# One mask by keys, transposed on TensorE, and x in fewer transfers, in a two-layer decoder

**Profile.** The page is one execution under the profiler, slowest core; times in us unless marked ns, Lnnn a source line. Parts: engine busy times, 40 slices in busy tenths (PEclk is TensorE's granted clock), DMA queues, the critical chain, the costliest instruction groups (busy, mean ns, idle before and its releaser), DMA issues.

```text
span 1808.5 us, 40392 instructions
## 1 busy us (share of the span) xinstructions
PE 1513.0 (84%) x14189; PEld 835.0 (46%) x14189; DVE 1316.3 (73%) x2512; ACT 1221.6 (68%) x2572; POOL 1148.6 (64%) x1542
## 2 busy tenths in 40 slices
PE   4899999999989854437889999999999999898963
PEld 2345555555545432323444455545555445554452
DVE  3456667777667536568889999999999999986531
ACT  1356566666656535476778888888888888885553
POOL 0133334444444442178778999999999999975364
PEclk6699889999899865567999999999999999999897
DMA  2112211221122014243343343333334333331100
GB/s 66 56 46 62 67 55 58 67 64 49 52 61 64 31 59 175 93 144 123 104 140 107 109 135 111 109 117 98 125 102 136 106 105 114 98 117 28 36 18 9
DMA packets 135223, 154.48 MB, mean 85 GB/s; under 512 B 26865, under 2 KB 105329, under 8 KB 134769
## 3 DMA queue, kind: packets, MB, share of 16 engines
q1 hardware_dynamic: 135024, 151.90, 26.2%
HBM read 121.44 MB, written 30.41 MB: 84 GB/s over the span
## 4 chain that ended last, share of the span: by engine, by line
POOL 19%; PE 19%; issue 9%; DVE 7%; ACT 3%; DMA 1%; SPq 0%; POOLq 0%; ACTq 0%; DVEq 0%
POOL x_all L2414 6%; POOL dA L2433 4%; POOL rstd L2362 3%; PE banks L1611 3%; PE banks L1820 2%; PE banks L472 2%; DVE mxn L2262 2%; DVE banks L2204 2%; PE banks L1658 2%; PE banks L1685 2%; PE banks L1705 1%; DVE x_all L2213 1%; PE banks L1664 1%; PE banks L1687 1%; POOL ve L2361 1%
## 5 line engine op out<-in xcount | busy, mean ns | idle before, releaser
L1035 DVE TENSOR_REDUCE mxn<-banks 128x4 bf16<-128x1024 f32 (+1 forms) x192 | 230.3, 1220 | 140.8 <-PE banks L622 78.7
L2204 DVE TENSOR_TENSOR_SCAN banks<-banks,x_all 128x512 f32<-128x512 f32 x256 | 306.3, 1215 | 21.4 <-POOL x_all L2414 14.2
L2414 POOL TENSOR_TENSOR x_all<-bc,ug 128x1024 f32<-128x1024 f32 x128 | 301.2, 2359 | 24.4 <-DMA bc<-bc_dram 19.7
L1917 ACT ACTIVATE banks<-step,aneg 128x255 f32<-128x255 f32 x512 | 221.0, 466 | 0.4
L1157 POOL TENSOR_SCALAR_AFFINE_SELECT bc<-bc 128x512 f32<-128x512 f32 x128 | 82.0, 641 | 217.0 <-ACT bc L906 216.0
L2213 DVE TENSOR_TENSOR x_all<-banks,bc 128x512 f32<-128x512 f32 x256 | 168.5, 676 | 9.9 <-POOL dA L2433 7.0
L2433 POOL TENSOR_TENSOR dA<-x_all 128x512 f32<-128x512 f32 x128 | 164.3, 1284 | 15.6 <-DVE x_all L2213 12.0
L2262 DVE TENSOR_REDUCE mxn<-banks 128x4 bf16<-128x1024 f32 x128 | 152.3, 1216 | 19.7 <-PE banks L1664 19.1
L1611 PE MATMUL banks<-dA,weights 128*128 128x512 f32 x256 | 146.5, 660 | 18.3 <-POOL dA L2433 16.7
L1157 POOL TENSOR_SCALAR_AFFINE_SELECT pT<-pT 128x512 f32<-128x512 f32 x128 | 81.0, 641 | 125.7 <-ACT pT L906 124.1
L2045 ACT ACTIVATE pT<-banks 128x1024 f32<-128x1024 f32 x128 | 129.5, 1023 | 42.9 <-PE banks L1691 41.8
(11 more groups left out here) (321 smaller groups left out, 3828.9 us busy)
## 6 DMA issues: line engine op xcount, KB each, us to landing
bc<-bc_dram SPq DMA_DIRECT2D x128, 512.0 KB, 4.4
qks<-rows_dram SPq DMA_DIRECT2D x300, 64.0 KB, 2.5
rows_dram<-hl SPq DMA_DIRECT2D x32, 256.0 KB, 2.5
dA<-rows_dram SPq DMA_DIRECT2D x128, 64.0 KB, 2.3
h_dram<-bc SPq DMA_DIRECT2D x16, 384.0 KB, 2.3
hin<-h_dram SPq DMA_DIRECT2D x16, 384.0 KB, 3.1
rows_dram<-hin SPq DMA_DIRECT2D x32, 128.0 KB, 1.8
mask_dram<-biases SPq DMA_DIRECT2D x16, 256.0 KB, 2.2
```

The lines of the kernel that those rows point to most:

```text
L1035: done(reduce_(rows[:, :, at:at + n], double(u).rearrange("p j (g s) -> p j g s", g=n), AX_X, ALU.max, negate=True), evac, u)
L1917: last = act(states(u)[:, n, 1:S], step[b % 2][:, e, 1:S], ACT.Exp, scale=aneg[:, at:at + 1])
L2204: nc.vector.tensor_tensor_scan(h, h, bx[:, g % 2, 512 * e:512 * e + 512], 0.0, ALU.mult, ALU.add).then_inc(scan_done, 1)
L2414: gtt(bx[:, g % 2, :].rearrange("p (e n s) -> p e n s", e=2, n=2), bc[:, g % SLOTS, 0:2, :].unsqueeze(1).broadcast_to([128, 2, 2, S]), ug[ ...
```

**Starting point.**

- time, median of 3 (lowest to highest): 1804.33 us (1784.52 to 1815.26)
- profiled execution: time, span: 1810.23 us, 1808.5 us
- mean granted TensorE clock: 0.897
- busy: PE, DVE, ACT, POOL: 84%, 73%, 68%, 64%
- first stage, up to about 692 us: PE 191.84 of 200 us busy from 200 to 400 us
- second stage, 900 to 1200 us: PE 276.31, DVE 277.81, ACT 254.20, POOL 268.66 of 300 us busy
- chain that ended last: POOL 19%, PE 19%, issue 9%, DVE 7%, ACT 3%

**Task.**

```python
x = _layernorm(x + L0_attn(x))          # causal attention twice, a convolution between
x = _layernorm(x + L0_xattn(x, ctx))    # cross attention
x = _layernorm(x + L0_ffn(x))           # quantised: needs max |x| over all 16 batches
x = _layernorm(x + L1_attn(x))          # Mamba: scan over 256 steps, 16 states
x = _layernorm(x + L1_xattn(x, ctx, mask_1x1xSxS_fk0, mask_Bx1x1xS_ff1))
x = _layernorm(x + L1_ffn(x))

# in L1_xattn:
inv_mask = 1.0 - attention_mask * padding_mask      # (256,256) * (16,1,1,256)
scores = einsum('bhqd,bhkd->bhqk', q, k) / sqrt(8.0)
attn = softmax(scores + inv_mask * -1000000000.0)   # over k
```

**Modification.** Only the mask by keys is made (5 steps earlier) and stored, half the bytes. The maxima take it as the weights of a product with the identity, which transposes it: four products of 128 by 256 in place of two of 128 by 512. x of batches 2 to 15 comes in two transfers in place of five, the first behind the masks' inputs, the second ahead of the feed-forward weights, in steps 1 and 2. The loads of `ff_rows` go. Batches 12 to 15 are neither stored nor loaded: the second stage reads them in `x_all`; one of two buffers of products gets a tensor of its own for that.

```diff
+KEPT = 12
@@ buffers
-        biases = pair("biases", [128, 2, 2, S], BF16)
+        biases = pair("biases", [128, 2, S], BF16)
-        pr = both[:, 8 * S:16 * S].rearrange("p (k e n s) -> p k e n s", k=2, e=2, n=2)
+        pr = [sb("pr", [128, 2, 2, S]), both[:, 8 * S:12 * S].rearrange("p (e n s) -> p e n s", e=2, n=2)]
@@ x_loads
-            return 16 * (1 if b < 4 else 1 + (b - 1) // 3)
+            return 16 if b < 6 else 32
@@ first stage, GpSimd: masks
-                    settle(gtt(mtmp[:, :, :], mk, ff_of(b, 1).broadcast_to([128, 2, S]), ALU.mult))
                     if b >= 2:
                         eng.wait_ge(mask_stored[k], 16 * (b // 2))
-                    gts(biases[k][:, 0, :, :], mtmp[:, :, :], -1.0, PADNEG, ALU.add, ALU.mult).then_inc(mask_made[0], 1)
                     for kb in (0, 1):
-                        last = gts(biases[k][:, 1, kb, :], mkt[:, kb, :], fft[:, b, kb:kb + 1], -PADNEG, ALU.mult, ALU.add)
-                    last.then_inc(mask_made[1], 1)
+                        last = gts(biases[k][:, kb, :], mkt[:, kb, :], fft[:, b, kb:kb + 1], -PADNEG, ALU.mult, ALU.add)
+                    last.then_inc(mask_made[k], 1)
...
-                    on(b9, masks)
+                    on(b4, masks)
@@ first stage, SyncE
                     if k == 0:
+                        sp.dma_start(w1[:, NM:N2], pack2[:, NM:N2]).then_inc(rest_loaded, 16)
+                        sp.dma_start(x_all[:, 4:12, :], xv[:, 4:12, :]).then_inc(x_in, 16)
+                    else:
+                        sp.wait_ge(rest_loaded, 16)
+                        sp.wait_ge(x_in, 16)
+                        sp.dma_start(x_all[:, 12:2 * B, :], xv[:, 12:2 * B, :]).then_inc(x_in, 16)
                         sp.dma_start(w1[:, NA:N1], pack1[:, NA:N1]).then_inc(rest_loaded, 16)
...
-                    if 1 <= s < 6:
-                        load_x(s - 1)
-                    if 6 <= s < 11:
-                        load_rest(s - 6)
-                    if s == 15:
-                        load_rest(5)
-                    on(b10, store_x)
-                    on(b11, store_masks)
+                    if 1 <= s < 3:
+                        load_rest(s - 1)
+                    on(b5, store_masks)
+                    if s - 10 < KEPT:
+                        on(b10, store_x)
@@ second stage, TensorE: maxima
                     for k in (0, 1):
-                        mm(three(r[:, k, :], 2), identb, biases[b % 2][:, 0, qb:qb + 1, :].broadcast_to([128, 2, S]),
-                           start=True, stop=False, skip_group_check=True)
+                        for kb in (0, 1):
+                            mm(three(r[:, k, :], 2)[:, :, 128 * kb:128 * kb + 128],
+                               biases[b % 2][:, kb, 128 * qb:128 * qb + 128],
+                               identb.unsqueeze(1).broadcast_to([128, 2, 128]),
+                               start=True, stop=False, skip_group_check=True)
@@ second stage, VectorE: down
-                    if b > 0:
+                    if 0 < b < KEPT:
                         eng.wait_ge(x_loaded[b % 2], 16 * ((b + 1) // 2))
-                    done(tt(xs8[0][:, :, :], product, xl[:, b % 2, :, :], ALU.add), evac, u)
+                    base = xl[:, b % 2, :, :] if b < KEPT else x_all[:, 2 * b:2 * b + 2, :]
+                    done(tt(xs8[0][:, :, :], product, base, ALU.add), evac, u)
```

More of the change, by code:

```diff
@@ L69 @@
          ("g1", 128), ("b1", 128), ("g2", 128), ("b2", 128), ("g3", 128), ("b3", 128),
-         ("gam", 128), ("bet", 128), ("mk", 512), ("mkt", 512), ("fft", 2 * B)]
+         ("gam", 128), ("bet", 128), ("mkt", 512), ("fft", 2 * B)]
 PACKB = [("identb", 128), ("cm0", 512)]
@@ L84 @@
 OFF2, N2 = offsets(PACK2)
-NM = OFF2["mk"][0]
-FF = 12
+NM = OFF2["mkt"][0]
 OFFB, NB = offsets(PACKB)
@@ L154, with program @@
 UC = plan_steps(STEP, STEPS)
-def program(nc, x, ctx_in, ff_rows, pack1, pack2, packb, x_dram, h_dram, mask_dram, bc_dram, rows_dram, out):
+def program(nc, x, ctx_in, pack1, pack2, packb, x_dram, h_dram, mask_dram, bc_dram, rows_dram, out):
     stack = ExitStack()
@@ L164, in pair @@
             return [sb(f"{name}{lane}", shape, dt) for lane in (0, 1)]
-        w1 = sb("weights", [128, max(N1, N2)])
+        w1 = sb("weights", [128, max(N1, NM + 4 * S)])
         wb = sb("wb", [128, NB], BF16)
@@ L260, in program @@
         hf = sb("hf", [128, 4, S])
-        hf2 = w1[:, OFF2["mk"][0]:OFF2["mk"][0] + 4 * S].rearrange("p (t s) -> p t s", t=4)
+        hf2 = w1[:, NM:NM + 4 * S].rearrange("p (t s) -> p t s", t=4)
         both = x_all[:, :, :].rearrange("p a c -> p (a c)")
         bx = both[:, 0:8 * S].rearrange("p (k n) -> p k n", k=2)
-        pr = both[:, 8 * S:16 * S].rearrange("p (k e n s) -> p k e n s", k=2, e=2, n=2)
+        pr = [sb("pr", [128, 2, 2, S]), both[:, 8 * S:12 * S].rearrange("p (e n s) -> p e n s", e=2, n=2)]
         hst = [bc[:, k, 0:3, :] for k in (0, 1)]
@@ L392, in cb @@
             return wb[0:rows, at:at + n]
-        def ff_of(b, n):
-            at = N1 + S * (b % FF)
-            return w1[:, at:at + S * n].rearrange("p (b s) -> p b s", b=n)
         def three(ap, k):
@@ L1083, in weights @@
                     if part == 0:
-                        eng.wait_ge(rest_loaded, 16)
+                        eng.wait_ge(rest_loaded, 32)
                         for k, name in ((0, "wg"), (3, "wu")):
@@ L1158, in causal @@
                                             channel_multiplier=-1).then_inc(masked["ab".index(t)], 1)
-                mk, mkt = three(c2("mk"), 2), three(c2("mkt"), 2)
+                mkt = three(c2("mkt"), 2)
                 fft = c2("fft").rearrange("p (b k) -> p b k", b=B)
@@ L1167, in masks @@
                     if b == 0:
-                        eng.wait_ge(rest_loaded, 32)
+                        eng.wait_ge(rest_loaded, 16)
                         settle(gts(mkt, mkt, PADNEG, None, ALU.mult))
-                    eng.wait_ge(rest_loaded, 16 * (3 + b // 4))
-                    if b > 0:
-                        eng.wait_ge(mask_made[0], b)
-                    settle(gtt(mtmp[:, :, :], mk, ff_of(b, 1).broadcast_to([128, 2, S]), ALU.mult))
                     if b >= 2:
                         eng.wait_ge(mask_stored[k], 16 * (b // 2))
-                    gts(biases[k][:, 0, :, :], mtmp[:, :, :], -1.0, PADNEG, ALU.add, ALU.mult).then_inc(mask_made[0], 1)
                     for kb in (0, 1):
-                        last = gts(biases[k][:, 1, kb, :], mkt[:, kb, :], fft[:, b, kb:kb + 1], -PADNEG, ALU.mult, ALU.add)
-                    last.then_inc(mask_made[1], 1)
+                        last = gts(biases[k][:, kb, :], mkt[:, kb, :], fft[:, b, kb:kb + 1], -PADNEG, ALU.mult, ALU.add)
+                    last.then_inc(mask_made[k], 1)
                 def bias0(b):
@@ L1277, in _ @@
                 xv = x.rearrange("b (k p) c -> p (b k) c", p=128)
[L1279 to L1283, removed]
                 def load_rest(k):
-                    if k > 0:
-                        sp.wait_ge(rest_loaded, 16 * k)
                     if k == 0:
-                        sp.dma_start(w1[:, NA:N1], pack1[:, NA:N1]).then_inc(rest_loaded, 16)
[L1292 to L1298, removed]
+                        sp.dma_start(w1[:, NM:N2], pack2[:, NM:N2]).then_inc(rest_loaded, 16)
[4 more added lines that the diff above has]
+                        sp.dma_start(x_all[:, 12:2 * B, :], xv[:, 12:2 * B, :]).then_inc(x_in, 16)
+                        sp.dma_start(w1[:, NA:N1], pack1[:, NA:N1]).then_inc(rest_loaded, 16)
                 def store_x(b):
@@ L1305, in store_masks @@
                 def store_masks(b):
-                    sp.wait_ge(mask_made[0], b + 1)
-                    sp.wait_ge(mask_made[1], b + 1)
-                    sp.dma_start(mask_dram[b], flat(biases[b % 2])).then_inc(mask_stored[b % 2], 16)
+                    sp.wait_ge(mask_made[b % 2], b // 2 + 1)
+                    sp.dma_start(mask_dram[b], biases[b % 2].rearrange("p k s -> p (k s)")).then_inc(mask_stored[b % 2], 16)
                 for s in range(STEPS_A):
@@ L1319, in _ @@
                     on(b1, load_keys)
-                    if 1 <= s < 6:
-                        load_x(s - 1)
-                    if 6 <= s < 11:
-                        load_rest(s - 6)
-                    if s == 15:
-                        load_rest(5)
-                    on(b10, store_x)
-                    on(b11, store_masks)
+                    if 1 <= s < 3:
[3 more added lines that the diff above has]
+                        on(b10, store_x)
                 for k in (0, 1):
                     sp.wait_ge(mask_stored[k], 16 * (B // 2))
-                sp.wait_ge(x_stored, 16 * B)
+                sp.wait_ge(x_stored, 16 * KEPT)
         barrier()
@@ L1684, in pairs @@
                     for r, j, p in two:
-                        mm(r, identb, biases[b % 2][:, 1, :, :], start=True, stop=False, skip_group_check=True)
```

(17 more changed lines are left out.)

**After the run.** The changed kernel takes 1780.99 us (median of 20 runs, 1770.47 to 1795.12) against 1802.29 us before (20 runs, 1784.52 to 1815.26). Some executions fall in a slower state, the profiled one of the kernel before (1810.23 us) among them; the ratios leave such executions out and so need not be the quotients of the medians beside them. The profiled execution of the changed kernel took 1788.74 us; each of the two is about 8 us longer than its kernel's median.

A forecast was written before the change was run, and what follows sets the result against it. TensorE was taken to bound the first stage; in the second TensorE, VectorE and GpSimd are all busy about nine tenths. The sum +10 - 8 + 4 gave 6 us more, 1810 us, between 1783 and 1828 eight times in ten.

The forecast's parts named there:

- The smaller mask transfers and the missing loads of x lie off the path: Second stage: smaller mask transfers and missing loads of x were taken not to affect the time; no us counted.
- Nothing else fills TensorE there: Start: TensorE idles while queries of batches 0 and 1 wait behind more bytes; 12 us added, less 2 for later x loads.
- The end of the first stage: Between VectorE's last maximum of x and the second stage: about 7 us go, 1 more from GpSimd's freed queue.
- The transposed maxima: Second stage: 256 added weight loads of 96 ns, upper bound 24.6 us, most hidden behind products; 4 us counted.

**Why the prediction was wrong.**

The main cause of the 20 us is bytes taken out of SyncE's queue in the first stage: four loads of the mask rows of 512 KB each, and 128 of the 256 KB of each mask store. Put back into the changed kernel as transfers that nothing uses, they brought the ratio from 0.9888 back to 0.9990 (0.9961 to 1.0020), 1793.01 us against 1794.86 before. The loads alone brought it to 0.9941, the stores alone to 0.9928; the shares are not settled, since either interval reaches that of the changed kernel. The kernel before with the mask part alone changed (one mask per batch, transposed on TensorE, no loads of mask rows) reached 0.9902, 1777.79 us. That these bytes cost the time is shown; how they reach TensorE is shown only in part.

The steps of the prediction, one by one:

- **"The smaller mask transfers and the missing loads of x lie off the path": the step that failed.** The prediction put them at nothing, because it judged transfers by who needs what they bring, and nobody reads a mask until the second stage. But the queries of each batch, which TensorE needs next, are issued behind them in the same queue. In the profiled execution of the changed kernel TensorE waited 1.59 us for the queries of batch 14 with 256 KB of stores ahead of them, and with the bytes put back 3.00 us with 896 KB ahead. The Trainium skill's page "DMA: Bandwidth & Descriptors", section "Queues, rings and completion order", says that each DMA engine takes the descriptors of a ring in order; by that, a query load starts on each engine only behind what was issued before it, and the waits of 1.59 and 3.00 us agree. Over the ten kernels profiled here this wait was 1.19 to 2.89 us with 256 KB ahead and 2.59 to 3.85 us with 768 or 896 KB. The loads of mask rows, 2 MB in sum, did not appear in the prediction at all. (The missing loads of x in the second stage were not tried apart.)
- **The clock was left out.** It is where the gain shows in the two profiled executions: over the whole first stage TensorE did the same work in 594.1 us of busy time before, at a granted clock of 0.87, and in 567.0 us after, at 0.92, and stood idle 97.9 us before and 100.0 after. With the bytes put back it was busy for 578.4 us at 0.89. In the four profiled kernels with all the bytes (the two here and two variants of the kernel before) the busy time was 577.7 to 594.1 us, in the four with half the mask bytes and without the loads of mask rows 566.5 to 573.2. At batch 14 the low clock follows a wait: after the 3.00 us the granted clock was 0.50 in the windows from 504 to 516 us, and after the 1.59 us it was low for 3 to 4 us. The Trainium skill's page "TensorE: Matmul & The Clock Gate", section "HAM oscillation — how this bites in real kernels", tells of a kernel whose waits for DMA let the clock fall, so that the next block starts slow; this trace agrees at that place, with 0.50 after the wait. It is not so after every wait: one of 1.46 us with the bytes put back was followed by no fall, and one of 3.04 us in the changed kernel by about 5 us at 0.50.
- **"Nothing else fills TensorE there": the start.** The prediction held that the larger loads of x at the start delay the first two batches for good. The two waits for queries did grow, from 11.22 to 12.22 and from 1.92 to 9.54 us, 8.6 us in sum, two thirds of the 12.7 forecast (which counted 1,880 KB ahead of the second wait, where the two transfers are 1,280 and 560 KB). That the loss stays until the end is not borne out: the kernel before with the two large transfers of x alone began the first maxima of batch 1 at 58.27 us in place of 50.49 and still had a ratio of 1.0004 (0.9973 to 1.0034), where 8 us lost would be 1.004. Later waits for queries were shorter there (1.9 us from 100 to 300 us, against 4.6), which accounts for a third of it; the rest is open.
- **The end of the first stage came out in size.** Between the last maximum of x and the second stage 7.8 us became 1.4, 6.4 us less where 7 were forecast. The source was another in part: with one mask per batch made and stored late again 3.8 us were left, so the halved mask gives about 4 us of it and the earlier time 2.4, where the prediction named the earlier time and the stores of x that go.
- **The transposed maxima were priced too high.** 4 us were counted for 256 added weight loads. From the first mask product to the first score product it is 0.53 us before and after, and TensorE is busy in the second stage for 918.90 us before and 918.26 after.

Two explanations that the traces suggest do not hold. GpSimd waited 36.0 us for mask stores before, and from 290 to 600 us TensorE waited 5.8 us for the layer norm whose scale GpSimd makes next; but the changed kernel with the masks made and stored late again has 41.2 us of this wait and a ratio of 0.9906, and the kernel before with the store one step earlier has 6.1 us of it left and stays at 0.9991; TensorE then waits longer for the queries (9.8 us from 290 to 600 us against 5.7). Nor is it mainly GpSimd's halved work: that work was still halved when the bytes were put back and the time returned, and the interval there leaves it at most 0.4%.

What stays open: the profiled executions show a longer wait and the low clock behind it at batch 14, but the 18 us that the bytes cost are not added up wait by wait, since executions of one kernel spread as widely as that. In sum the waits for loads of queries from 60 to 600 us were 12.9 us before, 16.4 after and 14.2 with the bytes put back, so they do not carry the gain; why the clock was higher over the stage is not shown beyond that place. Whether it is the order in SyncE's queue or the work of the DMA engines itself is not shown either: no run issued the same bytes from another queue. The four batches of x that stay on chip were not tried apart; with all 16 stored and the masks late, the mask part had 0.9902.

**What to carry to other kernels.**

A transfer that nobody waits for is not free when one that somebody waits for stands behind it in the same queue: look, ahead of each critical load, at the bytes issued just before it, and put them back as a transfer that nothing uses to learn what they cost. Compare not only the waits of TensorE but its busy time for the same work: here the waits in sum did not shrink, and what grew when the bytes were put back was the busy time of the first stage, from 567.0 to 578.4 us at a lower clock. When a wait is taken away, look for the one that stands right behind it before counting the gain: with GpSimd's wait gone, TensorE waited for a DMA instead.

**What the hardware showed.**

A short wait can cost more than its length: after 1.59 us of waiting for queries, TensorE ran with a granted clock of 0.85, 0.50 and 0.80 in the next three windows of 2 us, which is the lower of its two levels (1.2 and 2.4 GHz) for 3 to 4 us. Not every wait does so, and the stretch is no measure of the wait: one of 1.46 us was followed by no fall, one of 3.04 us by about 5 us at 0.50 and one of 3.00 us by about 11. And doubling the number of weight loads and products over the same columns, at 128 by 128 weights and 256 columns per product, did not lengthen the stretch at all: 0.53 us either way.
